# The recurrence's stream product on the pool engine, the key table and the Gram products in halves

## The chip, the cores and the metric

The kernel runs on one core of a Trainium2 chip. The metric is device time in microseconds (us): three runs of the kernel before gave 683.63, 684.37 and 684.96 us, with a median of 684.37. Its engines are named as in the profile: PE multiplies matrices (PEld is its weight load), DVE is the vector engine, ACT the scalar engine, POOL the general engine, and SP issues transfers.

## The reference, cut to what matters

The program is one decoder layer on a batch of 4 sequences of 1024 tokens. The part that is changed is the recurrence at its start; for each sequence and each token:

```python
xz = einsum('btd,ed->bte', x, Win);  xi, z = split(xz, 2)        # 512 channels each
lam = exp(-8 * softplus(omega) * sigmoid(xi @ Wl.T + bl))         # the decay
v = xi @ Wv.T + bv
def step(h_prev, (x_t, v_t, lam_t)):
    vh = sum(v_t * h_prev);  vv = sum(v_t * v_t)
    Qh = h_prev - 2.0 * v_t * (vh / vv)                            # a reflection
    h = lam_t * Qh + (1.0 - lam_t) * x_t
    return h, h
attn = (silu(z) * h) @ Wout.T
```

After it come a layer norm, an alignment of a second input to the tokens by dynamic time warping, another layer norm, a product with a matrix built from a sparse spectrum, and a last layer norm. They are not touched.

## The kernel before, in words

The step is a chain over time, so the kernel takes the tokens in 8 groups of 128 for all 4 sequences at once, and each group in 4 chunks of 32 tokens (`NCH` = 4, `L` = 32). The 512 channels lie on 128 partitions in 4 column blocks. A chunk of one tensor is then 128 partitions by 512 numbers (4 blocks, 4 sequences, 32 tokens), and a group is 128 by 2048, all in float32.

For each group the kernel makes, ahead of time:
- `lam`, `V` and `X`: the decay, v and the input, by matmuls on PE (L201) that ACT brings into SBUF (L401 and L407, L414, L479);
- `S`: running sums of `lam` by a scan on DVE (L580), and `Ex` and the second form of `S`, by exponentials on ACT (L446, L473);
- `U` = `Ex` times `V` (L595, by chunks) and the table `KB`. Its first part is `V` times `S` (L601, by chunks, counted on the semaphore `s_kb`). Its second part is `X`, after `X` was multiplied by `lam` minus 1 (L615, by chunks), times `S` (L620, one instruction for the whole group);
- `V` times `lam`, written over `V` (L606, one instruction for the whole group); the steps below call it the stream's product with its decay;
- the Gram products (L227): 64 small matmuls of `U` with `KB`, 16 for each chunk. All 64 waited for the full count on `s_kb`;
- from the Gram products a triangular 32 by 32 inverse per chunk and sequence, by doubling. It starts on DVE with L630 and goes to L653, and then runs through four levels, in each of which PE (L242, L251), ACT (L419) and DVE (L660 to L670) hand over to each other.

Then the chain of the group runs over its 4 chunks. In each chunk PE makes two small products (L259, L267), and DVE three instructions: `E` = `V` times a PSUM row (L688), `E` minus `X` (L692), and the scan that gives the states `H` (L694). While the chain of group g runs on DVE, the tables of group g+1 are made between its steps: this order is written out by hand in `body` and `makes`. PE has its own handwritten order, in which single matmuls of L201 stand between the small products (`stream`), and POOL has no work in the recurrence at all. The tables have two buffers for `lam`, `V` and `X` (even and odd groups), one for the others. Groups 1 to 6 are made inside loops, group 0 ahead of them and group 7 behind them. In the code `g` is the group whose chain runs, and `G` = g + 1 the one whose tables are made.

Of the kernel before, what the change touches and what calls it, by code (L numbers as in the profile page):

```python
# [18 lines left out]
NCH = 4  # L19
# [42 lines left out]
def recurrence_stage(nc, sems, dram, HG, X1, ahead, cst):  # L62
# [8 lines left out]
    with ExitStack() as ctx:  # L71
# [118 lines left out]
        def _(te):  # L190
# [27 lines left out]
                    last.then_inc(pe[kind], 1)  # L218

            def gram(G, par):  # L220
                te.wait_ge(s_kb, (NCH + 1) * (G + 1))
                te.wait_ge(s_u, NCH * (G + 1))
                for n in range(NCH):
                    for c in range(CT):
                        for b in range(B):
                            s = (n * CT + c) * B + b
                            last = te.matmul(GR[L * b:L * b + L, 2 * L * n:2 * L * (n + 1)], U[:, s, :],  # L227
                                             KB[:, s, :, :], start=(c == 0), stop=(c == CT - 1))
                last.then_inc(pe_gram, 1)
# [159 lines left out]
        def _(act):  # L389
# [133 lines left out]

            group_loop(act, body)

        @program_of("vector")
        def _(dve):
            consts = [(idle, 0.0), (E, 0.0), (lam[0], 0.0), (lam[1], 0.0), (S, 0.0), (keep, 1.0), (Sd, 0.0)]
# [71 lines left out]
                    dve.wait_ge(pe_gram, G)  # L600
                dve.tensor_tensor(KB[:, chunk(n), 0, :], V[par][:, chunk(n), :], S[:, chunk(n), 0:L], ALU.mult).then_inc(s_kb, 1)  # L601

            def make_a(G, par):
                dve.wait_ge(s_lam, CT * (G + 1))
                dve.wait_ge(s_kb, (NCH + 1) * G + NCH)
                dve.tensor_tensor(V[par][:, :, :], V[par][:, :, :], lam[par][:, :, 1:L1], ALU.mult).then_inc(s_a, 1)  # L606

            def make_b(G, par, i):
                own = chunk(i)
                dve.wait_ge(ev["x"], CT * (G + 1))  # L610
# [5 lines left out]
                                         ALU.subtract, ALU.mult).then_inc(s_nb, 1)  # L616

            def make_kb(G, par):
                dve.wait_ge(s_nb, NCH * (G + 1))
                dve.tensor_tensor(KB[:, :, 1, :], X[par][:, :, :], S[:, :, 1:L1], ALU.mult).then_inc(s_kb, 1)  # L620

            def mask(k):
                return tri[:, k, :].unsqueeze(1).broadcast_to([P, NCH, L])
# [58 lines left out]
            def chain_end(g, par, n):  # L682
                q = NCH * g + n
                h1 = H[n]
                s0 = n * CB
                dve.wait_ge(pe_p, q + 1)
                p_all = CP[:, 0:P].rearrange("p (b l) -> p b l", b=B).unsqueeze(1).broadcast_to([P, CT, B, L])
                dve.tensor_tensor(E[:, :, 1:L1].rearrange("p (c b) l -> p c b l", c=CT),  # L688
                                  V[par][:, s0:s0 + CB, :].rearrange("p (c b) l -> p c b l", c=CT), p_all,
                                  ALU.mult).then_inc(s_e, 1)  # L690
                dve.wait_ge(s_e, 3 * q + 2)
                dve.tensor_tensor(E[:, :, 1:L1], E[:, :, 1:L1], X[par][:, s0:s0 + CB, :], ALU.subtract).then_inc(s_e, 1)  # L692
                dve.wait_ge(s_e, 3 * q + 3)
                dve.tensor_tensor_scan(h1[:, :, :].rearrange("p s l -> p (s l)"), flat(lam[par], n),  # L694
                                       E[:, :, :].rearrange("p s l -> p (s l)"), 0.0, ALU.mult, ALU.add).then_inc(s_h, 1)
# [29 lines left out]
            def body(g, par, do_chain, do_vx, do_zl):  # L725
                nxt = 1 - par

                def makes(n, after):

                    if n == 1 and not after:  # L730
                        make_u(g + 1, nxt, 0)
                    if n == 1 and after:
                        make_u(g + 1, nxt, 1)
                        make_k(g + 1, nxt, 0)
                    if n == 2 and not after:
                        make_k(g + 1, nxt, 1)
                        make_k(g + 1, nxt, 2)
                    if n == 2 and after:
                        make_u(g + 1, nxt, 2)
                        make_k(g + 1, nxt, 3)  # L740
                    if n == 3 and not after:
                        make_b(g + 1, nxt, 0)
                        make_b(g + 1, nxt, 1)
                    if n == 3 and after:
                        make_u(g + 1, nxt, 3)
                        make_b(g + 1, nxt, 2)

                before_last = do_vx and not do_zl
                if do_chain:
                    chain_end(g, par, 0)  # L750
                for n in range(1, NCH):
                    if do_vx:
                        makes(n, False)
                    elif do_chain:
                        gate(g, n - 1)
                    if do_chain:
                        chain_start(g, par, n)
                    if do_vx:
                        makes(n, True)
                    else:  # L760
                        if n == 1:
                            inverse(4)
                            moments(6)
                        if n == 2:
                            moments(7)
                        if n == 3:
                            inverse(6)
                            moments(8)
                    if do_chain:
                        chain_end(g, par, n)  # L770
                if not do_vx:
                    moments(9)
                if do_vx:
                    make_b(g + 1, nxt, 3)
                    make_kb(g + 1, nxt)
                    make_a(g + 1, nxt)
                    if before_last:
                        moments(0, 1)
                    t_start(g + 1, nxt)

                for n in range(NCH):
                    if do_zl:
                        prefix(g + 2, par, n)
                    if before_last:
                        if n == 0:
                            inverse(0)
                        if n in (1, 2):
                            moments(n + 1)
                        if n == 3:
                            inverse(2)  # L790
                    if do_chain and do_vx and n < NCH - 1:
                        gate(g, n)
                    if do_vx:
                        if n == NCH - 1:
                            chain_start(g + 1, nxt, 0)
                        level(g + 1, nxt, n)
                if before_last:
                    moments(4, 5)
                if do_chain:
                    gate(g, NCH - 1)  # L800
                    dve.wait_ge(s_g, NCH * (g + 1))
                if not do_vx:
                    inverse(8)
# [1214 lines left out]
def build_program(nc, dram):  # L2018
    with ExitStack() as ctx:
# [15 lines left out]
        with ExitStack() as sems:  # L2035
            rec, done = recurrence_stage(nc, sems, dram, HG, X1, ahead, cst)
            Zd = ctx.enter_context(nc.sbuf_tensor("Zd", [P, 2, CPITCH], F32))
            general = general_recurrence_stage(nc, sems, dram, HG, X1, ahead, cst, done)
            Cs = ctx.enter_context(nc.sbuf_tensor("Cs", [P, PARTS, B, D], BF16))
            Cr = ctx.enter_context(nc.sbuf_tensor("Cr", [P, B + 1, D], BF16))  # L2040
            turn = {"eyeb": ctx.enter_context(nc.sbuf_tensor("eyeb", [P, P], BF16)),
                    "eye2": ctx.enter_context(nc.sbuf_tensor("eye2", [P, P], BF16)),
                    "flip": ctx.enter_context(nc.sbuf_tensor("flip", [P, P], BF16)),
                    "meet": ctx.enter_context(nc.sbuf_tensor("meet", [P, 2, W, L], F32)),
                    "unit": ctx.enter_context(nc.sbuf_tensor("unit", [P, 2, L], BF16)),
                    "inside": ctx.enter_context(nc.sbuf_tensor("inside", [P, 2, W - 1, L], BF16)),
                    "ones": ctx.enter_context(nc.sbuf_tensor("ones_b", [P, P], BF16))}
            project = project_and_distance_stage(nc, sems, dram, HG, X1, Zd, Cs, Cr, turn, ahead, cst, done)

            block = sems.enter_context(nc.Block())  # L2050

            @block.sync
            def _(sp):
                rec["sync"](sp)
                general["sync"](sp)
                project["sync"](sp)

            @block.gpsimd
            def _(pool):
                project["gpsimd"](pool)  # L2060

            @block.tensor
            def _(te):
                rec["tensor"](te)
                general["tensor"](te)
                project["tensor"](te)

            @block.scalar
            def _(act):
                rec["scalar"](act)  # L2070
                general["scalar"](act)
                project["scalar"](act)

            @block.vector
            def _(dve):
                rec["vector"](dve)
                general["vector"](dve)
                project["vector"](dve)
# [102 lines left out]
```

## Time and profile before

| | before |
|---|---|
| median of three runs | 684.37 us |
| the profiled execution, its own time | 687.67 us |
| its span, first to last instruction | 685.9 us |
| mean granted TensorE clock | 0.888 |
| PE busy | 593.5 us (87%) |
| DVE busy | 569.6 us (83%) |
| ACT busy | 348.2 us (51%) |
| POOL busy | 11.3 us (2%), 26 instructions |

The recurrence takes the first 393 us of the span. In it a group takes about 41.6 us. In the stretch from 197 to 239 us, which is about one group, PE is busy for 40.20 of 42 us, DVE for 38.20, ACT for 23.75 and POOL for none, and the granted clock is 1.00, the 2.4 GHz level. The time of a row is its start from the first instruction of the span and then its length, both in microseconds. Instructions of an engine that follow each other on one line are merged into a row with a count. A matmul in float32 shows as two records.

### The profile page before, as it was taken

The page shows a single profiled execution, that of the slowest core. Times are in us where ns is not written, and L with a number is a line of the kernel's source. Part 1 is how long each engine was busy: PE and PEld are TensorE (multiplying, and loading weights), DVE is VectorE, ACT ScalarE, POOL GpSimd, SP SyncE. Part 2 cuts the span into 40 slices and gives each one's busy share as a digit, 9 for nine tenths or more (in the row PEclk, how much of TensorE's full clock was granted, in tenths as well). Part 3 has the DMA queues.
Part 4 walks back from the last instruction along what each step waited for, and adds up shares of the span by engine and source line. Part 5 has one row for each costly group of instructions (what it writes and reads, how often), then busy time and mean ns, then how long its engine had stood idle before and what let it go on. Part 6 is the DMA issues. An engine that isn't in the chain of part 4 may idle for free. (4 is left out here: it accounts for less than half of the span.)

```text
span 685.9 us, 24092 instructions
## 1 busy us (share of the span) xinstructions
PE 593.5 (87%) x10078; PEld 361.7 (53%) x10078; DVE 569.6 (83%) x1828; ACT 348.2 (51%) x786; POOL 11.3 (2%) x26
## 2 busy tenths in 40 slices
PE   9999999999999999999888799996677744758996
PEld 3434435444444444444366677776665423546885
DVE  4257798998989989899887879877899988888995
ACT  2375664647456464564701265562124141855897
POOL 0000000000000000000000040000001000000000
PEclk9999999999999999999989999997558555555999
DMA  9001010000101002000220120002000000000113
GB/s 296 22 1 33 2 32 3 5 26 0 31 0 31 0 0 67 0 31 0 84 73 2 64 53 2 4 2 82 4 5 0 2 2 3 4 3 2 62 62 124
DMA packets 22759, 20.91 MB, mean 30 GB/s; under 512 B 1114, under 2 KB 20885, under 8 KB 22677
## 3 DMA queue, kind: packets, MB, share of 16 engines
q1 hardware_dynamic: 22677, 19.77, 9.2%
q8 instruction: 57, 0.93, 0.5%
q14 instruction: 25, 0.20, 0.1%
HBM read 15.58 MB, written 4.19 MB: 29 GB/s over the span
## 5 line engine op out<-in xcount | busy, mean ns | idle before, releaser
L201 PE MATMUL bank<-x_all 128*128 (+1 forms) x512 | 251.1, 614 | 2.7 <-ACT X L479 1.2
L201 PEld LDWEIGHTS bank<-x_all 128*128 128x128 f32 x512 | 87.1, 189 | 75.3 <-issue 62.6
L1221 PE MATMUL b_bank<-wout,HG 128*128 128x256 f32 x176 | 45.0, 400 | 0.9 <-ACT x_all L462 0.9
L396 ACT ACTIVATE HG<-bank 128x512 f32 (+1 forms) x32 | 19.0, 594 | 48.5 <-PE bank L201 48.5
L580 DVE TENSOR_TENSOR_SCAN S<-keep,lam 128x528 f32<-128x528 f32 x32 | 39.9, 1255 | 2.0 <-DVE St L653 1.2
L1556 PE MATMUL c_bank<-tri,Zd 32*32 32x32 f32 x1472 | 29.8, 252 | 13.3 <-issue 11.5
L694 DVE TENSOR_TENSOR_SCAN H<-lam,E 128x528 f32<-128x528 f32 x32 | 40.2, 1257 | 1.1
L1603 PE MATMUL c_bank<-unit,Zd 32*32 32x32 bf16 x616 | 20.8, 193 | 23.3 <-DVE Zd L1836 19.8
L1556 PEld LDWEIGHTS c_bank<-tri,Zd 32*32 32x32 f32 x1472 | 28.2, 174 | 15.7 <-issue 15.7
L1796 DVE TENSOR_TENSOR_SCAN HG<-HG 128x65 f32<-128x65 f32 x92 | 32.5, 354 | 4.5 <-ACT HG L1710 1.1
L1221 PEld LDWEIGHTS b_bank<-wout,HG 128*128 128x128 f32 x176 | 32.6, 195 | 6.7 <-issue 1.1
L1836 DVE TENSOR_TENSOR_SCAN Zd<-F,Zd 128x65 bf16<-128x65 bf16 x93 | 32.8, 353 | 4.1 <-ACT F L1699 0.8
L233 PEld LDWEIGHTS bank<-idle 128*32 128x32 bf16 x76 | 7.0, 92 | 54.2 <-ACT Ym L419 23.3
L1939 PE MATMUL d_bank<-Mf,x2T 128*128 128x256 f32 x128 | 32.9, 379 | 0.0
L1603 PEld LDWEIGHTS c_bank<-unit,Zd 32*32 32x32 bf16 x616 | 13.3, 97 | 31.4 <-DVE Zd L1836 24.0
L414 ACT ACTIVATE V<-bank,bias 128x512 f32<-128x512 f32 x32 | 20.8, 677 | 17.4 <-PE bank L201 17.4
L419 ACT ACTIVATE Ym<-bank 128x128 f32<-128x128 f32 x32 | 8.9, 278 | 38.9 <-PE bank L242 38.9
L439 ACT ACT_TABLE_LOAD x22 | 28.2, 1283 | 0.4
L407 ACT ACTIVATE lam<-bank,bias 128x384 f32<-128x384 f32 (+1 forms) x36 | 15.9, 477 | 22.8 <-PE bank L201 15.4
L259 PEld LDWEIGHTS bank<-H,x_all 128*32 128x32 f32 x1024 | 11.8, 111 | 26.8 <-DVE H L694 23.7
L479 ACT ACTIVATE X<-bank 128x512 f32<-128x512 f32 x32 | 17.0, 587 | 16.4 <-PE bank L201 16.4
L660 DVE TENSOR_TENSOR gm<-bank,tri 128x128 f32<-128x128 f32 x32 | 9.3, 292 | 18.7 <-PE bank L251 18.7
(250 smaller groups left out, 1278.4 us busy)
## 6 DMA issues: line engine op xcount, KB each, us to landing
x_all<-in_x_t SPq DMA_DIRECT2D x16, 256.0 KB, 3.2
x_all<-in_x_tok SPq DMA_DIRECT2D x8, 512.0 KB, 4.3
out_y<-x_all SPq DMA_DIRECT2D x7, 512.0 KB, 2.9
HG<-in_wlv_t SPq DMA_DIRECT2D x2, 1024.0 KB, 9.3
x_all<-in_win_t SPq DMA_DIRECT2D x2, 512.0 KB, 6.9
ctxT<-in_ctx_t SPq DMA_DIRECT2D x1, 616.0 KB, 5.5
HG<-in_win SPq DMA_DIRECT2D x1, 512.0 KB, 5.8
wout<-in_wout_t SPq DMA_DIRECT2D x1, 512.0 KB, 8.7
```

The lines of the kernel that those rows point to most:

```text
L201: return te.matmul(PJ[c][:, :], lhs, xT[:, at(par), k].rearrange("p o b t -> p (o b) t"), start=(k == 0), stop=(k == KD - 1))
L396: act.activation(HG[:, c, :, bass.ds(G * GT, GT)], PJ[c][:, :].rearrange("p (b t) -> p b t", b=B), ACT.Silu).then_inc(ev["z"], 1)
L414: act.activation(seg(V[par], c), bank_view(c), ACT.Identity, bias=bias[:, 1, c:c + 1]).then_inc(ev["v"], 1)
L439: act.activation(tab[:, i:i + 1], cst["eps"][:, 0:1], function)
L580: dve.tensor_tensor_scan(flat(S, n), keep[:, :, :].rearrange("p s l -> p (s l)"), flat(lam[par], n), 0.0, ALU.mult, ALU.add).then_inc(s_sc ...
L694: dve.tensor_tensor_scan(h1[:, :, :].rearrange("p s l -> p (s l)"), flat(lam[par], n), E[:, :, :].rearrange("p s l -> p (s l)"), 0.0, ALU. ...
L1221: last = te.matmul(PO[n % 2][:, 0:D], token_tile(HG[:, c], i), wout[:, c, :], start=(c == 0), stop=(c == CT - 1))
L1556: last = te.matmul(turned[i % 2][q, at:at + CW], src, cst["tri"][q, 0, :], start=True, stop=True)
L1603: te.matmul(out, E[q, k, m], plus, start=True, stop=False)
L1796: dve.tensor_tensor_scan(R[:, k + 1, 1:RW], M[:, k % RING, :], Dk[:, k, :], R[:, k + 1, 0:1], ALU.min, ALU.add).then_inc(s_row, 1)
L1836: dve.tensor_tensor_scan(S[:, k, 1:TW], F[:, k, 0:LC + 1], E[:, k, 0:LC + 1], S[:, k, 0:1], ALU.add, ALU.mult).then_inc(s_path, 1)
L1939: last = te.matmul(PF[j % 4][:, 0:D], x2T[:, j % 4, k, :], Mf[:, k, :], start=False, stop=(k == KD - 1))
```

## The change

`V` times `lam` moves from DVE to POOL. There it is four instructions, one for each chunk. POOL waits for the group's decay, for the first part of `KB` and for `U`, since both read `V` before it is written over. DVE now waits for POOL's four, once for each group, at the first chunk of the chain. The second part of `KB` is made by two instructions on DVE, of two chunks each. The Gram products wait at chunks 0 and 2 for the half that they read, and not at the start for all.

```diff
             def gram(G, par):
-                te.wait_ge(s_kb, (NCH + 1) * (G + 1))
                 te.wait_ge(s_u, NCH * (G + 1))
                 for n in range(NCH):
+                    if n % 2 == 0:
+                        te.wait_ge(s_kb, (NCH + 2) * G + NCH + 1 + n // 2)
                     for c in range(CT):
...
+        @program_of("gpsimd")
+        def _(pool):
+            def body(g, par, do_chain, do_vx, do_zl):
+
+                if do_vx:
+                    G, nxt = g + 1, 1 - par
+                    pool.wait_ge(s_lam, CT * (G + 1))
+                    pool.wait_ge(s_kb, (NCH + 2) * G + NCH)
+                    pool.wait_ge(s_u, NCH * (G + 1))
+                    for n in range(NCH):
+                        own = slice(CB * n, CB * (n + 1))
+                        pool.tensor_tensor(V[nxt][:, own, :], V[nxt][:, own, :], lam[nxt][:, own, 1:L1], ALU.mult).then_inc(s_a, 1)
+
+            group_loop(pool, body)
...
-            def make_a(G, par):
-                dve.wait_ge(s_lam, CT * (G + 1))
-                dve.wait_ge(s_kb, (NCH + 1) * G + NCH)
-                dve.tensor_tensor(V[par][:, :, :], V[par][:, :, :], lam[par][:, :, 1:L1], ALU.mult).then_inc(s_a, 1)
-
...
             def make_kb(G, par):
+
                 dve.wait_ge(s_nb, NCH * (G + 1))
-                dve.tensor_tensor(KB[:, :, 1, :], X[par][:, :, :], S[:, :, 1:L1], ALU.mult).then_inc(s_kb, 1)
+                for half in range(2):
+                    own = slice(2 * CB * half, 2 * CB * (half + 1))
+                    dve.tensor_tensor(KB[:, own, 1, :], X[par][:, own, :], S[:, own, 1:L1], ALU.mult).then_inc(s_kb, 1)
...
                 dve.wait_ge(pe_p, q + 1)
+                if n == 0:
+                    dve.wait_ge(s_a, NCH * (g + 1))
...
                     make_b(g + 1, nxt, 3)
                     make_kb(g + 1, nxt)
-                    make_a(g + 1, nxt)
...
             def _(pool):
+                rec["gpsimd"](pool)
                 project["gpsimd"](pool)
```

DVE's queue at the end of a group's four chunk steps, from the last scan of the states (`H`) to the first instruction of the triangular inverse (`gm`), before:

```order
L694 SCALAR_TENSOR_TENSOR H<-lam,E 128x528 [waits s_e]
L615 SCALAR_TENSOR_TENSOR X<-lam,X 128x512 [waits s_lam,ev_x]
L620 TENSOR_TENSOR KB<-X,S 128x64x32 [waits s_nb]
L605 ISA [waits s_lam]
L606 TENSOR_TENSOR V<-V,lam 128x2048 [waits s_kb]
L630 TENSOR_TENSOR gm<-bank,tri 128x256 [waits pe_gram]
```

and the same place in DVE's queue now:

```order
L710 SCALAR_TENSOR_TENSOR H<-lam,E 128x528 [waits s_e]
L626 SCALAR_TENSOR_TENSOR X<-lam,X 128x512 [waits s_lam,ev_x]
L634 TENSOR_TENSOR KB<-X,S 128x32x32 [waits s_nb]
L634 TENSOR_TENSOR KB<-X,S 128x32x32
L644 TENSOR_TENSOR gm<-bank,tri 128x256 [waits pe_gram]
```

The product over `V` is gone from this queue and `KB`'s second part stands in it twice, with half the columns each.

PE's queue around the Gram products of one group (the matmuls that read `KB`), before:

```order
L201 MATMUL bank<-x_all 128x512 [waits ev_l]
L201 MATMUL bank<-x_all 128x512
L221 REGISTER_ALU
L227 MATMUL bank<-KB,x_all 32x64 [waits s_u,s_kb]
L227 MATMUL bank<-KB,x_all 32x64 x63
L259 MATMUL bank<-H,x_all 32x1 [waits s_h]
```

and now:

```order
L201 MATMUL bank<-x_all 128x512 [waits ev_l]
L201 MATMUL bank<-x_all 128x512
L224 ISA [waits s_u]
L228 MATMUL bank<-KB,x_all 32x64 [waits s_kb]
L228 MATMUL bank<-KB,x_all 32x64 x31
L224 REGISTER_ALU
L228 MATMUL bank<-KB,x_all 32x64 [waits s_kb]
L228 MATMUL bank<-KB,x_all 32x64 x31
L260 MATMUL bank<-H,x_all 32x1 [waits s_h]
```

The 64 matmuls keep their order and their place behind the two of L201; a second wait stands in the middle of them.

## Rows read from the trace of the kernel before

**Rows 1.** One line: the key table's second part, its count, length and who waited
```profile
L620 DVE TENSOR_TENSOR KB<-X,S x8: 2291/2291/2291, 56.6 to 348.7; 128x2048 f32<-128x2048 f32 x8
...
  PE bank L227: 3.4, 7
```
**Rows 2.** Timeline of DVE, one group: start us, length us, engine, line, op, out<-in
```profile
220.04 0.68 DVE L595 TENSOR_TENSOR x_all<-Ex,V 128x512 f32<-128x512 f32 x1
220.64 0.68 DVE L615 SCALAR_TENSOR_TENSOR X<-lam,X 128x512 f32<-128x512 f32 x1
221.24 0.68 DVE L688 TENSOR_TENSOR E<-V,bank 128x512 f32<-128x512 f32 x1
221.96 0.69 DVE L692 TENSOR_TENSOR E<-E,X 128x512 f32<-128x512 f32 x1
222.68 1.26 DVE L694 TENSOR_TENSOR_SCAN H<-lam,E 128x528 f32<-128x528 f32 x1
223.86 0.67 DVE L615 SCALAR_TENSOR_TENSOR X<-lam,X 128x512 f32<-128x512 f32 x1
224.56 2.29 DVE L620 TENSOR_TENSOR KB<-X,S 128x2048 f32<-128x2048 f32 x1
226.77 2.28 DVE L606 TENSOR_TENSOR V<-V,lam 128x2048 f32<-128x2048 f32 x1
228.97 0.42 DVE L630 TENSOR_TENSOR gm<-bank,tri 128x256 f32<-128x256 f32 x1
```
**Rows 3.** Timeline of PE, the same group; in brackets idle before and who ended it
```profile
224.39 1.98 PE L201 MATMUL bank<-x_all 128*128 x4 [0.18 <-ACT lam L407]
226.90 1.99 PE L227 MATMUL bank<-KB,x_all 128*32 128x64 f32 x128 [0.53 <-DVE KB L620]
229.09 2.84 PE L201 MATMUL bank<-x_all 128*128 x6
```
**Rows 4.** Timeline of one DVE instruction with half of L620's columns
```profile
408.89 1.22 DVE L1333 TENSOR_TENSOR cf<-cf,Cs 128x1024 f32<-128x1024 f32 x1
```
**Rows 5.** Timelines of PE and DVE, group 0
```profile
59.83 0.59 PE L201 MATMUL bank<-x_all 128*128 128x512 f32 x1
60.35 1.99 PE L227 MATMUL bank<-KB,x_all 128*32 128x64 f32 x128
62.42 0.42 DVE L630 TENSOR_TENSOR gm<-bank,tri 128x256 f32<-128x256 f32 x1 [1.28 <-PE bank L227]
```
**Rows 6.** Timeline of PE, group 7
```profile
351.05 1.99 PE L227 MATMUL bank<-KB,x_all 128*32 128x64 f32 x128 [0.23 <-DVE KB L620]
355.19 0.20 PE L259 MATMUL bank<-H,x_all 128*32 128x1 f32 x2 [1.90 <-issue]
```
**Rows 7.** Timeline of POOL, its two-input instructions
```profile
397.99 1.02 POOL L1201 TENSOR_TENSOR inside<-tri,wave 128x480 bf16<-128x480 f32 x1
398.98 1.09 POOL L1203 TENSOR_TENSOR meet<-tri,wave 128x512 f32<-128x512 f32 x1
400.03 1.05 POOL L1204 TENSOR_TENSOR meet<-tri,wave 128x512 f32<-128x512 f32 x1
...
526.89 0.69 POOL L1533 TENSOR_TENSOR Mf<-Mf,eye 128x128 f32<-128x128 f32 x1 [56.76 <-ACT Mf L1721]
```
**Rows 8.** Timeline of DVE beside these instructions of POOL
```profile
398.27 0.89 DVE L1375 TENSOR_SCALAR x_all<-x_all,mv,rs 128x256 f32<-128x256 f32 x1
400.12 0.42 DVE L1363 TENSOR_TENSOR x_all<-x_all,b_bank 128x256 f32<-128x256 f32 x1 [0.96 <-PE b_bank L1221]
...
526.05 1.22 DVE L1780 TENSOR_TENSOR up<-HG 128x1024 bf16<-128x1024 f32 x1
527.19 0.54 DVE L1796 TENSOR_TENSOR_SCAN HG<-HG 128x65 f32<-128x65 f32 x1
```
**Rows 9.** Two lines of DVE: ns of the shortest, median and longest instruction
```profile
L1375 DVE TENSOR_SCALAR x_all<-x_all,mv,rs x22: 411/414/891, 396.0 to 460.5; 128x256 f32<-128x256 f32 x22
L1796 DVE TENSOR_TENSOR_SCAN HG<-HG x92: 345/352/544, 471.1 to 548.3; 128x65 f32<-128x65 f32 x92
```

## The prediction, on record before the changed kernel ran

> **What bounds the kernel now.** I read the page first: in the recurrence PE and DVE are both busy nearly all the time and POOL is empty, so the engine to be relieved is really loaded and the engine that is to help is free. The question is then which wait ends last where the moved work stood. For that I read the line of the key table's second part: it is made 8 times, 2.29 us each, and PE's Gram products waited for it 7 times, 3.4 us in all, about 0.49 each [rows 1]. Then the timelines of DVE and PE in one group, side by side. DVE ends KB at 224.56 + 2.29 = 226.85, PE starts the Gram products at 226.90 and ends them at 228.89, and DVE starts gm, which reads them, at 228.97, 0.08 later [rows 2, 3]. Between KB and gm DVE makes V times lam, which is followed by gm at 228.97 as well. So this product costs DVE 2.28 us of busy time, but it lies almost exactly beside the Gram products: taking it away alone moves gm by nothing. What holds gm is the scan of H (end 223.94), X (end 224.53), KB (2.29), Gram products (1.99).
>
> **The change part by part.**
>
> V times lam off DVE: worth 0 for gm, as just said. After it DVE only idles longer before gm.
>
> KB and the Gram products in halves: the first half is 1024 columns, 1.22 us in the nearest row [rows 4], so it ends at 225.78; the second starts 1.14 after the first did (two DVE instructions without a wait between them overlap by 0.08, as L620 and L606 do) and ends at 226.92. PE isn't free at 225.78: in its queue the two matmuls of L201 stand ahead, which wait for ACT's lam and end at 226.37 [rows 3]. Records of successive matmuls overlap by 0.07 (in group 0, where nothing is waited for, the same kind of row ends at 60.42 and the Gram products start at 60.35 [rows 5]). So the first half starts at 226.30, takes 1.00, and the second, ready at 226.97, finds its data waiting: the Gram products start 226.90 - 226.30 = 0.60 earlier, and gm, since DVE is free by then, 0.60 earlier too. The matmuls behind them on PE (229.09) start earlier by the same, so all of the group moves. By itself that is 6 x 0.60 = 3.6 us over groups 1 to 6. In group 0 the Gram products already start when PE gets to them [rows 5]: 0. In group 7 PE waited only 0.23 [rows 6]: 0.2 to 0.3. Sum without a price: 3.9 us. The extra wait in the middle of the Gram products and DVE's wait for POOL ahead of the chain I cost at 0.1 in all: both are satisfied early, since the chain that needs POOL's work starts only behind the whole inverse. If they weren't covered, each would be a few hundredths per group.
>
> V times lam on POOL: a 128x512 product of two SBUF tensors is 1.09 and 1.05 us there, and the second starts 1.05 after the first [rows 7]. I take 1.05, four of them 4.2 us per group. POOL may start when U's last chunk is done, 220.04 + 0.68 = 220.72 [rows 2]. If POOL's work were beside DVE's at no price, nobody would see it. The trace of before has no POOL work in the recurrence, but it has a few places where both engines run, and they speak against that. The scan L1796 takes 352 ns in the median of 92, and 544 once, the one at 527.19 [rows 9, 8]: it lies beside POOL's product, which had itself been held up. That product, 128 columns, was issued at 526.89, while DVE's L1780 ran to 527.27; it ended at 527.58, 0.31 after L1780, and the scan ended at 527.73, 0.15 after the product. L1375 takes 414 ns in the median and 891 at 398.27, ending at 399.16, 0.15 after POOL's product that ended at 399.01 [rows 7 to 9]. So in both rows the two engines took turns by whole instructions, in the order in which they came. The DVE instruction at 400.12, whose second input is in PSUM, took its usual 0.42 beside a product of POOL: that kind isn't held. In the Trainium skill, "SBUF — State Buffer", section "Who interferes with whom", a vector instruction with two SBUF inputs and a POOL instruction that reads SBUF exclude each other for the whole instruction, and whichever is first blocks the other. The trace agrees, with the 544 ns and 891 ns above, and on the PSUM input with the 0.42. By that rule the sum is the one that follows; without it, it is the first rival's, 680.6.
>
> Here nearly all that DVE does from 220.7 to gm has two SBUF inputs: X, E minus X, the scan, X, KB, KB; only L688 reads PSUM [rows 2]. From the rows a held DVE instruction ends later than POOL's by its own length less 0.20 (0.352 - 0.15). Taking turns, one group then runs:
> - X ends 221.32. POOL's first: 221.32 to 222.37, L688 beside it. E minus X (0.69) ends 222.37 + 0.49 = 222.86, late by 0.21.
> - POOL's second: to 223.91. The scan (1.26) ends 224.97, late by 1.03.
> - POOL's third: to 226.02. X (0.67) ends 226.49, late by 1.96.
> - POOL's fourth: to 227.54. KB's first half (1.22) ends 228.56, late by 2.78; the second 1.14 later, 229.70.
> PE's own matmuls are late by the scan's 1.03 and ready at 227.33, so the Gram products now wait for KB: first half 228.61 to 229.6, second from 229.75 to 230.75, gm at 230.83. Before it was 228.97: the group is 1.86 us longer, 2.46 of price less the 0.60.
>
> Groups 1 to 6: 6 x 1.86 = 11.2. Group 7: the same scan, X and KB, Gram products late by 1.9; the 1.90 of PE idle that shows behind them isn't a wait for data [rows 6], so I take all 1.9. Group 0: DVE had 1.4 us of room there, PE being last; the same turns end the second half of KB at 61.68 and gm comes at 62.8 in place of 62.42 [rows 5]: 0.4. The sum is 11.2 + 1.9 + 0.4 + 0.1 = 13.6 us. Against the profiled execution (687.67, of which 685.9 span) that is 701.3. The profiled one lies 3.3 above the median of the runs; set on the median, 684.37 + 13.6 = 698.0.
>
> The bounds of the price. From below: POOL's work costs nobody anything, a gain is left (0 per group). From above: a held instruction runs its full length after POOL's (nothing of it overlaps): 0.2 more at each of four turns, 0.8 per group and 5.6 in all, 703.6. I take the middle value since both held rows show the 0.15.
>
> **The rivals.**
>
> *No contention: faster.* POOL's reads don't hold these instructions; the group is 0.60 shorter. For it: only a handful of DVE instructions beside POOL's are in the trace, the held scan is 65 columns, and four POOL products among full-size DVE work weren't seen. Against: both long rows are the longest of 92 and 22. 684.37 - 3.9 + 0.1 = 680.6. It decides from the point where POOL's four products hold DVE for less than 0.60 per group together, a quarter of the 2.46 worked out.
>
> *POOL is put off instead of DVE: about the same, a little slower.* If DVE's back-to-back instructions keep what they hold, POOL gets in at gaps: its first product beside L688 (E minus X late by 0.21), the others from KB's end at 227.1 on, one beside the wait for the Gram products and gm, one or two among DVE's small dependent steps before the inverse, at some 0.7 together. 0.21 - 0.60 + 0.7 = 0.3 per group, 2.2 in all: 686.6. Against it: POOL's product in the trace got its turn right behind L1780, although DVE's scan had already been issued at 527.19 [rows 7, 8].
>
> *POOL slower still.* The two products of the row repeat one operand's values, by the code; with two full ones, or when it is held, POOL could take 1.3 each. 0.25 more at each of four turns: 1 per group, 7 in all: 705.
>
> **How the numbers follow.** Turns as worked out 0.62; POOL put off 0.14; no contention 0.14; POOL slower still 0.10. The predicted time is the first's, 698.0. The range reaches down over the case in which POOL is put off, 685.5, and up to the bound with full lengths, 704.0; outside are no contention and most of the last, a little under 2 in 10. From 0.2% on (1.4 us), about what a measurement of this kernel tells from no change, the case of a POOL that is put off may land within: faster 0.14, same 0.06, slower 0.80.
>
> **What would show each step.** In the changed kernel's profile: POOL's four products from about 221 in each group, with gaps between them where they are held; the scan of H in the fourth chunk longer than its 1.26 (near 2.3), and E minus X, X and KB's first half above their 0.69, 0.67 and 1.22 in the same chunk, while the first three chunks keep their lengths; L688 at 0.68. The Gram products in two blocks, the second behind KB's second half; gm some 0.08 behind it; PE's wait for KB above 0.53. The distance from one group's KB to the next near 43.4 us in place of 41.5. The prediction is wrong if these lengths stay as they were: then the distance is 40.9 and the sum is the rival's.

## The result and the profile after

The changed kernel takes 699.64 us (four runs, 699.21 to 700.47) against 684.66 for the kernel before (four runs): a ratio of 1.0225, 95% interval 1.0203 to 1.0247, or 15.0 us slower. The prediction was 698.0 us, with a range of 685.5 to 704.0.

The page of the changed kernel, parts 1 and 5. A row of part 5 is line, engine, operation, names, count, busy time and mean length of one, then idle time before it and who ended it:

```profile
PE 593.1 (85%) x10078; PEld 361.0 (52%) x10078; DVE 576.0 (83%) x1828; ACT 347.8 (50%) x786; POOL 66.4 (10%) x58
...
L538 POOL TENSOR_TENSOR V<-V,lam 128x512 f32<-128x512 f32 x32 | 54.5, 1732 | 308.9 <-DVE x_all L611 308.9
L710 DVE TENSOR_TENSOR_SCAN H<-lam,E 128x528 f32<-128x528 f32 x32 | 46.2, 1445 | 1.1
L626 DVE SCALAR_TENSOR_TENSOR X<-lam,X 128x512 f32<-128x512 f32 x32 | 28.4, 911 | 0.3 <-DVE H L623 0.3
L634 DVE TENSOR_TENSOR KB<-X,S 128x1024 f32<-128x1024 f32 x16 | 26.7, 1708 | 0.3
```

DVE lost 18 us of work (8 products of 2.28) and is still busy for 576.0 us, 6.4 more than before. The scans of H have a mean of 1445 ns; before all of them were 1.26 us like the one in [rows 2]. POOL's products, 1.05 in [rows 7], have a mean of 1.73.

The same group on DVE, in order of time (compare [rows 2]):

```profile
225.94 0.68 DVE L611 TENSOR_TENSOR x_all<-Ex,V 128x512 f32<-128x512 f32 x1
226.54 0.68 DVE L626 SCALAR_TENSOR_TENSOR X<-lam,X 128x512 f32<-128x512 f32 x1
227.14 0.68 DVE L704 TENSOR_TENSOR E<-V,bank 128x512 f32<-128x512 f32 x1
227.85 0.95 DVE L708 TENSOR_TENSOR E<-E,X 128x512 f32<-128x512 f32 x1
228.84 2.12 DVE L710 TENSOR_TENSOR_SCAN H<-lam,E 128x528 f32<-128x528 f32 x1
230.88 1.60 DVE L626 SCALAR_TENSOR_TENSOR X<-lam,X 128x512 f32<-128x512 f32 x1
232.51 2.09 DVE L634 TENSOR_TENSOR KB<-X,S 128x1024 f32<-128x1024 f32 x1
...
236.96 0.42 DVE L644 TENSOR_TENSOR gm<-bank,tri 128x256 f32<-128x256 f32 x1 [1.22 <-PE bank L228]
```

and POOL and PE beside it (compare [rows 3]):

```profile
226.76 1.49 POOL L538 TENSOR_TENSOR V<-V,lam 128x512 f32<-128x512 f32 x1 [36.82 <-DVE x_all L611]
228.22 1.62 POOL L538 TENSOR_TENSOR V<-V,lam 128x512 f32<-128x512 f32 x1
229.81 2.12 POOL L538 TENSOR_TENSOR V<-V,lam 128x512 f32<-128x512 f32 x1
231.89 1.62 POOL L538 TENSOR_TENSOR V<-V,lam 128x512 f32<-128x512 f32 x1
...
231.41 1.98 PE L201 MATMUL bank<-x_all 128*128 x4 [1.30 <-ACT lam L408]
234.65 2.23 PE L228 MATMUL bank<-KB,x_all 128*32 128x64 f32 x128 [1.26 <-DVE KB L634]
```

Read the ends. X ends at 227.22 and POOL's first product 1.03 later, at 228.25; E minus X ends 0.55 after that. POOL's second ends 1.04 after E minus X, at 229.84, and the scan 1.12 after that. The third ends 0.97 after the scan, and X 0.55 after it. The fourth ends 1.03 after X, at 233.51, and the first half of KB 1.09 after that. That is one instruction of POOL and one of DVE in turn, four times. L704, which reads PSUM, keeps its 0.68 beside a product of POOL. DVE's instruction for the last chunk of U starts 5.90 later than in [rows 2]; gm would then stand at 234.87 and stands at 236.96: the group is 2.09 us longer. From gm of group 1 to gm of group 6 (106.13 to 324.08) a group takes 43.59 us, before (104.44 to 312.01) 41.51.

### The profile page after: what moved, and what is told of

Its sections match the earlier page's. It is cut to its first block and busy times, and to the rows that moved or that the text cites. A ratio compares the mean times of both kernels' runs of the same rounds, so it can differ in the third digit from the quotient of the medians.

```text
span 697.9 us, 24150 instructions
## 1 busy us (share of the span) xinstructions
PE 593.1 (85%) x10078; PEld 361.0 (52%) x10078; DVE 576.0 (83%) x1828; ACT 347.8 (50%) x786; POOL 66.4 (10%) x58
## 5 line engine op out<-in xcount | busy, mean ns | idle before, releaser
L201 PE MATMUL bank<-x_all 128*128 (+1 forms) x512 | 251.2, 614 | 9.4 <-ACT lam L408 7.8
L201 PEld LDWEIGHTS bank<-x_all 128*128 128x128 f32 x512 | 87.1, 189 | 82.0 <-issue 62.6
L538 POOL TENSOR_TENSOR V<-V,lam 128x512 f32<-128x512 f32 x32 | 54.5, 1732 | 308.9 <-DVE x_all L611 308.9
L710 DVE TENSOR_TENSOR_SCAN H<-lam,E 128x528 f32<-128x528 f32 x32 | 46.2, 1445 | 1.1
L626 DVE SCALAR_TENSOR_TENSOR X<-lam,X 128x512 f32<-128x512 f32 x32 | 28.4, 911 | 0.3 <-DVE H L623 0.3
L634 DVE TENSOR_TENSOR KB<-X,S 128x1024 f32<-128x1024 f32 x16 | 26.7, 1708 | 0.3
```

The costliest lines, as they stand in the source:

```text
L201: return te.matmul(PJ[c][:, :], lhs, xT[:, at(par), k].rearrange("p o b t -> p (o b) t"), start=(k == 0), stop=(k == KD - 1))
L538: pool.tensor_tensor(V[nxt][:, own, :], V[nxt][:, own, :], lam[nxt][:, own, 1:L1], ALU.mult).then_inc(s_a, 1)
L626: dve.scalar_tensor_tensor(X[par][:, own, :], lam[par][:, own, 1:L1], 1.0, X[par][:, own, :], ALU.subtract, ALU.mult).then_inc(s_nb, 1)
```

## The experiments

The distance from gm to gm measures most of them best, since the rest of the program hardly touches it. Where a group's length is given, it is the mean from gm of group 1 to gm of group 6. Times are medians; the kernel before ran beside them at 684.45 to 684.60.

**The kernel before, once more.** The profiled execution shown of before lay 3 us above the median, so the same kernel ran as if it were another.

> The kernel before, unchanged, run as if it were another. Its ratio should be 1.000; its profile shows how long the recurrence and the rest take in an execution near the median, since the one shown of before lay 3 us above it. If the recurrence ends at about 389 us here, the halves alone (391.2) cost what their runs say; if at 391, their 1.8 us are in no place of the recurrence.

684.32 us, ratio 0.9991 (0.9978 to 1.0005), a group 41.51 us again. The profiled execution has a span of 683.0 and its recurrence ends at 390.7, in place of 685.9 and 393.3. So a group's length is the same in both. The start of the program differs by 1.2 us (gm of group 0 at 61.24 and 62.42), and the stretch from gm of group 7 to the end of the recurrence by 1.4 (37.91 and 39.29). I take this one where ends are compared.

**The halves alone.** V times lam on DVE as before, one instruction behind the second half; POOL empty:

```diff
+            def make_a(G, par):
+                dve.wait_ge(s_lam, CT * (G + 1))
+                dve.wait_ge(s_kb, (NCH + 2) * G + NCH)
+                dve.tensor_tensor(V[par][:, :, :], V[par][:, :, :], lam[par][:, :, 1:L1], ALU.mult).then_inc(s_a, 1)
...
                     make_kb(g + 1, nxt)
+                    make_a(g + 1, nxt)
...
-                rec["gpsimd"](pool)
```

> The halves of the key table and of the Gram products alone; V times lam stays on DVE as one instruction behind the second half. My theory (the product on DVE lies exactly beside the Gram products, and then becomes what holds gm): the product starts at 226.84 in the time of the group shown of before and gm at 229.04 in place of 228.97, 0.4 us slower in all, 685. Rival (the halves are worth their 0.60 per group whatever else DVE does): 681.

```profile
224.48 2.36 DVE L639 TENSOR_TENSOR KB<-X,S 128x1024 f32<-128x1024 f32 x2
226.75 2.28 DVE L632 TENSOR_TENSOR V<-V,lam 128x2048 f32<-128x2048 f32 x1
228.96 0.42 DVE L649 TENSOR_TENSOR gm<-bank,tri 128x256 f32<-128x256 f32 x1
```

In these rows of DVE gm stands directly behind V times lam and waits for nothing else. A group takes 41.59 us, 0.08 more than before, where 0.07 was worked out. The halves save nothing while V times lam is DVE's and stands there. The whole ran at 686.48, ratio 1.003 (1.0016 to 1.0045), more than the group explains, so it ran again:

> The halves alone once more, V times lam on DVE in one instruction. The first time it ran 0.3% above before, where 0.1% was worked out. 685.0 if the rest was noise between builds and runs; 686.5 again if there is a cost that the group's timeline (41.59 us in place of 41.51) doesn't show.

686.37 us, ratio 1.0033 (1.0017 to 1.0049). It is not noise. In its first profile the recurrence ends at 391.05, 0.3 behind the kernel before run again, and 1.4 us more lie in the stages after it, which have the same instructions. There the distance grows in five steps of 0.2 to 0.4 us between 490 and 635 us, in both profiles at the same instructions. Three are an idle of 0.3 us ahead of a scan of DVE, whose cause isn't shown. Two are waits for PE, whose granted clock is lower in the 3 us before them (0.64 and 0.67 in place of 1.00 and 0.74). Other kernels show such differences too, smaller ones: differences of a microsecond between whole kernels are therefore not read here as differences of the recurrence.

**The halves with no product at all.** V times lam is left out:

> The halves, and V times lam left out on every engine (this part of the computation is not done). It shows what the change could give at no price. My theory: gm comes 0.60 earlier in groups 1 to 6 and 0.3 in group 7 at most, so 684.7 - 3.9 = 680.8, a distance from gm to gm of 40.9 us, and the scan of H at 1.26 everywhere. Rival (the chip loses more to something else in the change, as the second wait inside the Gram products): 683 or more.

```profile
222.25 2.36 DVE L634 TENSOR_TENSOR KB<-X,S 128x1024 f32<-128x1024 f32 x2
226.06 0.42 DVE L644 TENSOR_TENSOR gm<-bank,tri 128x256 f32<-128x256 f32 x1 [1.45 <-PE bank L228]
...
222.08 1.98 PE L201 MATMUL bank<-x_all 128*128 x4 [0.18 <-ACT lam L408]
224.00 1.99 PE L228 MATMUL bank<-KB,x_all 128*32 128x64 f32 x128
```

680.78 us, ratio 0.9951 (0.9935 to 0.9967), a group 40.92 us: the 0.59 per group that the halves were worth, seen. In group 7 more came than was expected: gm stands 40.80 us behind gm of group 6, before 41.98, so 1.18 less, where 0.3 at most was worked out (the reason is given under group 7 below). The Gram products start behind L201 with no wait, and the wait in their middle costs nothing (1.99 for all, as before). It is the most that the change could have given, and the price of POOL in the change is then 43.59 - 40.92 = 2.67 us per group.

**POOL alone.** The change without the halves:

```diff
...
-                for half in range(2):
-                    own = slice(2 * CB * half, 2 * CB * (half + 1))
-                    dve.tensor_tensor(KB[:, own, 1, :], X[par][:, own, :], S[:, own, 1:L1], ALU.mult).then_inc(s_kb, 1)
+                dve.tensor_tensor(KB[:, :, 1, :], X[par][:, :, :], S[:, :, 1:L1], ALU.mult).then_inc(s_kb, 1)
```

The Gram products again wait at their start for the whole table.

> V times lam on POOL as in the change, but the key table's second part in one instruction and the Gram products waiting for all of it. My theory: the same four turns, the table ends 2.15 behind POOL's last, then 1.99 of Gram products: gm 0.8 later than in the change in each of seven groups, 699.6 + 5.5 = 705. Rival (the halves themselves cost, and POOL alone would be harmless): below 690.

706.79 us, ratio 1.0334 (1.0306 to 1.0362), a group 44.39 us: 0.80 more than in the change, as worked out. So POOL is the whole loss, and the halves give back 0.8 of it. The time is 1.8 above the 705 expected, and that lies in group 7: from gm of group 6 to gm of group 7 it is 45.73 us, in the change 43.17. There PE had idled 4.91 us for KB, and its Gram products took 3.64 in place of 1.99 at a granted clock of 0.50, the 1.2 GHz level.

**Half of the work on POOL.** Chunks 0 and 1 of V times lam; 2 and 3 are left out:

> As the change, but POOL makes only the first two chunks of V times lam; the other two are left out of the computation. Turns by whole instructions: E minus X late by 0.27, the scan by 0.85 more, and X and the key table at their own lengths (0.67 and 1.22); gm 0.52 later than before, 684.7 + 6 x 0.52 = 688. If the price were in proportion to POOL's work (half of the 15 us): 692. If POOL slowed DVE evenly for as long as it runs, X and the table would be a little longer too.

```profile
222.46 0.96 DVE L708 TENSOR_TENSOR E<-E,X 128x512 f32<-128x512 f32 x1
223.45 2.11 DVE L710 TENSOR_TENSOR_SCAN H<-lam,E 128x528 f32<-128x528 f32 x1
225.49 0.66 DVE L626 SCALAR_TENSOR_TENSOR X<-lam,X 128x512 f32<-128x512 f32 x1
226.18 2.36 DVE L634 TENSOR_TENSOR KB<-X,S 128x1024 f32<-128x1024 f32 x2
```

687.77 us, ratio 1.0055 (1.0038 to 1.0072), a group 42.01 us, 0.50 above before. Two products of POOL hold two instructions of DVE, in the order in which they come, and what follows has its own length again. Half of POOL's work costs 1.09 us of the 2.67. E minus X reads neither `V` nor `lam` and is held all the same, so the hold doesn't come from both engines using one tensor.

**One instruction of POOL for all of it.** Does the turn belong to the instruction, or to smaller pieces?

```diff
-                    for n in range(NCH):
-                        own = slice(CB * n, CB * (n + 1))
-                        pool.tensor_tensor(V[nxt][:, own, :], V[nxt][:, own, :], lam[nxt][:, own, 1:L1], ALU.mult).then_inc(s_a, 1)
+                    pool.tensor_tensor(V[nxt][:, :, :], V[nxt][:, :, :], lam[nxt][:, :, 1:L1], ALU.mult).then_inc(s_a, 1)
```

> As the change, but POOL makes V times lam in one instruction of 2048 columns, some 4.2 us. If the turn is a whole instruction: E minus X is held once, for about 3.4 us, the scan and all behind it keep their lengths, gm 0.7 later than in the change, 703. If the two engines take turns in smaller pieces than an instruction, several DVE instructions are stretched as in the change or less, and the time is 700 or below.

```profile
231.09 4.47 POOL L536 TENSOR_TENSOR V<-V,lam 128x2048 f32<-128x2048 f32 x1 [39.66 <-DVE x_all L609]
...
232.18 3.93 DVE L706 TENSOR_TENSOR E<-E,X 128x512 f32<-128x512 f32 x1
236.14 1.26 DVE L708 TENSOR_TENSOR_SCAN H<-lam,E 128x528 f32<-128x528 f32 x1
...
238.02 2.36 DVE L632 TENSOR_TENSOR KB<-X,S 128x1024 f32<-128x1024 f32 x2
244.52 0.42 DVE L642 TENSOR_TENSOR gm<-bank,tri 128x256 f32<-128x256 f32 x1 [4.14 <-PE bank L228]
```

E minus X, 0.69 by itself, takes 3.93 and ends 0.55 behind POOL's instruction; nothing after it is stretched. So the turn is a whole instruction, even one of 4.47 us. On this the theory was right. The time was not: 714.21 us, ratio 1.0452 (1.0428 to 1.0476), against 703. DVE's wait for the Gram products of 4.14 us shows where the rest went. The table by stretches of that place (us in the stretch, busy us of PE, PEld, DVE, ACT, POOL with counts, and then the granted clock of PE as a share of 2.4 GHz):

```profile
232.00:236.00 4.00, 2.43 (x6) 0.76 (x4) 3.97 (x2) 0.59 (x1) 3.56 (x1) 1.00 0.01 2
236.00:239.00 3.00, 1.14 (x2) 0.63 (x3) 2.93 (x4) 1.55 (x5) 0.00 (x0) 0.61 0.00 0
239.00:241.00 2.00, 2.00 (x4) 0.54 (x2) 1.38 (x2) 1.42 (x2) 0.00 (x0) 0.50 0.00 0
241.00:243.00 2.00, 2.00 (x57) 1.44 (x60) 0.00 (x0) 0.60 (x1) 0.00 (x0) 0.50 0.00 0
```

PE had idled 3.42 us for lam, which waits for the scan behind the held instruction, and came back at 1.2 GHz: its four records of L201 took 3.78 in place of 1.98 and the Gram products 2.88 in place of 1.99. That is 2.7 us beside the hold, and this group takes 46.83 us. Three other groups, whose mean granted clock is 1.00, take 44.14 to 44.27: the hold alone, 0.6 above the change. In the change the granted clock is 1.00 from gm of group 0 to gm of group 6, so nothing of this is in the loss of those groups.

**POOL that only writes.** In place of the products a single column's product and four times zeros over 128x512 of Ex; V times lam is left out:

```diff
...
+                    pool.tensor_tensor(tiny[:, 0:1], lam[nxt][:, 0, 1:2], lam[nxt][:, 0, 1:2], ALU.mult).then_inc(s_a, 1)
                     for n in range(NCH):
-                        own = slice(CB * n, CB * (n + 1))
-                        pool.tensor_tensor(V[nxt][:, own, :], V[nxt][:, own, :], lam[nxt][:, own, 1:L1], ALU.mult).then_inc(s_a, 1)
+                        pool.memset(Ex[:, CB * n:CB * (n + 1), :], 0.0).then_inc(s_a, 1)
...
```

ACT, which makes the next group's Ex, waits for the zeros.

> As the change, but V times lam is left out of the computation, and POOL, released by the same waits, makes one product of a single column and then writes zeros four times over 128x512 of Ex, which nobody needs any more: work that only writes SBUF, about 2 us from 0.1 behind U's last chunk, so beside E minus X and the scan. If it is POOL's reading that holds DVE: these keep 0.69 and 1.26, and the time is that without any product, 681. If any POOL instruction on SBUF holds a DVE instruction with two SBUF inputs: E minus X and the scan are longer, by 0.5 or more together, 684 or more.

```profile
218.54 1.92 POOL L540 MEMSET Ex<- 128x512 f32 x4
...
219.18 0.69 DVE L710 TENSOR_TENSOR E<-E,X 128x512 f32<-128x512 f32 x1
219.91 1.26 DVE L712 TENSOR_TENSOR_SCAN H<-lam,E 128x528 f32<-128x528 f32 x1
```

681.11 us, ratio 0.9957 (0.9938 to 0.9977), a group 40.89 us, as with nothing on POOL. The zeros run from 218.54 to 220.46 beside E minus X and the scan, and these keep their lengths. No DVE instruction from gm of group 0 to gm of group 7 is longer than with no product by more than 0.01 us. So a POOL instruction that only writes SBUF doesn't hold DVE. The products read it as well, and that is what is left as the cause.

**POOL later.** It waits for both halves of the table, so it starts in DVE's wait for the Gram products:

```diff
-                    pool.wait_ge(s_kb, (NCH + 2) * G + NCH)
+                    pool.wait_ge(s_kb, (NCH + 2) * (G + 1))
```

> As the change, but POOL waits for both halves of the key table, so it starts while DVE waits for the Gram products. Turns by whole instructions: the first two of POOL's products lie beside that wait, gm (whose second input is in PSUM) and the reduction, at no price; the third and fourth hold the two-input steps of the inverse, 1.1 us together; 1.1 - 0.6 = 0.5 per group, 688, with 692 if the small one-input steps are held as well. Rival (POOL beside DVE costs the same wherever it is put): 699.6.

```profile
229.60 1.20 POOL L538 TENSOR_TENSOR V<-V,lam 128x512 f32<-128x512 f32 x1 [37.79 <-DVE KB L634]
230.75 1.19 POOL L538 TENSOR_TENSOR V<-V,lam 128x512 f32<-128x512 f32 x1
231.88 1.19 POOL L538 TENSOR_TENSOR V<-V,lam 128x512 f32<-128x512 f32 x1
233.01 1.19 POOL L538 TENSOR_TENSOR V<-V,lam 128x512 f32<-128x512 f32 x1
...
230.97 0.42 DVE L644 TENSOR_TENSOR gm<-bank,tri 128x256 f32<-128x256 f32 x1 [1.45 <-PE bank L228]
231.43 0.42 DVE L646 TENSOR_REDUCE vc<-gm 128x8 f32<-128x256 f32 x1
232.10 1.00 DVE L655 TENSOR_SCALAR w<-w 128x4 f32<-128x4 f32 x1
...
233.39 0.96 DVE L659 TENSOR_TENSOR N<-N,w 128x128 f32<-128x128 f32 x1
```

692.41 us, ratio 1.0126 (1.0091 to 1.0162), a group 42.37 us: the 692 of the second case. The first two products lie beside the wait, gm and the reduction at no price. The third holds a tensor_scalar of four columns (L655), 1.00 for 0.17, and the fourth the product N times w, 0.96 for 0.29. The first of these has a single SBUF tensor, as the L1375 of [rows 8] had. The Trainium skill, "SBUF — State Buffer", section "Who interferes with whom", names copy, cast and tensor_scalar as instructions that can enter a mode with two ports and then exclude POOL as well; the two tensor_scalar rows agree, and the reduction beside POOL at 0.42 agrees with that page's "never contends" for it. POOL by itself is 1.19 with a start every 1.13, a little above the 1.05 that I took.

**DVE makes it, in its waits.** The halves, V times lam by chunks on DVE: two beside the Gram products, one each in the waits of the third and fourth level; POOL empty:

```diff
...
                     make_kb(g + 1, nxt)
+                    make_a(g + 1, nxt, 0)
+                    make_a(g + 1, nxt, 1)
...
                         if n == NCH - 1:
                             chain_start(g + 1, nxt, 0)
+                        if n >= NCH - 2:
+                            make_a(g + 1, nxt, n)
```

> The halves, and V times lam on DVE by chunks: two behind the second half of the key table, beside the Gram products (ready 228.04 where gm comes at 228.37), one in the wait of 0.36 in the third level of the inverse, one in the wait of 0.69 in the fourth. POOL has nothing. My theory: 0.60 less 0.24 for the third level, 0.36 gained per group, 682.3. Rival (the levels' waits are not free, a chunk in them costs its 0.6): 0.6 - 1.2, 688.

```profile
225.71 1.29 DVE L633 TENSOR_TENSOR V<-V,lam 128x512 f32<-128x512 f32 x2
227.25 0.42 DVE L650 TENSOR_TENSOR gm<-bank,tri 128x256 f32<-128x256 f32 x1 [0.25 <-PE bank L228]
```

682.16 us, ratio 0.997 (0.9957 to 0.9984), a group 41.08 us. The first two chunks leave 0.25 of the wait over. It is faster than both kernels, by 2.3 us (0.3%) on the one before and 17.5 on the changed one, with the same amount of work on DVE as before.

The third chunk in the second step of the chain, in place of the third level:

```diff
                 dve.tensor_copy(E[:, :, 0:1], h0[:, :, L:L1]).then_inc(s_e, 1)
+                if n == 1:
+                    make_a(g, par, 2)
...
```

> The halves, and V times lam on DVE by chunks: two beside the Gram products, the fourth in the wait of 0.69 in the fourth level of the inverse, the third in the wait of the second chain step for PE (0.39, behind which a wait of 0.24 for ACT takes up the rest). All four are covered, so the group is as long as with no product at all, 40.9 us: 681. Rival (the second chain step holds what follows it): 682.2 or more, as with the third chunk in the third level.

682.48 us, ratio 0.9974 (0.996 to 0.9988), a group 41.01 us, 0.09 above the 40.92 with no product and 0.07 below the last one, and 1.5 above the 681 expected for the whole. Its recurrence ends at 386.4, like that with no product (386.5) and 1.4 before the last one's 387.8, but 1.1 of that lies ahead of gm of group 0. Its later stages took 1.0 us longer in the profiled executions (293.1 and 292.1 from there to the end of the span), and the whole is no faster. So the third chunk's new place is worth 0.07 us per group at most, and differences like that of the later stages stay open.

**POOL in that wait.** Chunks 0 and 1 on POOL, released by the second half of the table; 2 and 3 on DVE where the last kernel has chunks 2 and 3:

> The halves; V times lam in two chunks on POOL, released by the second half of the key table, so beside DVE's wait for the Gram products, gm and the reduction, none of which has two SBUF inputs; the other two chunks on DVE, in the chain step and in the fourth level. If only the place decides and not that POOL works at all: no DVE instruction is longer, 681. If POOL's work costs DVE wherever it is: 685 or more.

684.1 us, ratio 0.9984 (0.9969 to 0.9999). A group takes 41.07 us, nearly what it takes with POOL empty (41.01), and no DVE instruction from gm of group 0 to gm of group 7 is longer than with no product by more than 0.01 us. So POOL costs nothing where DVE waits or does work that isn't held, and it gains nothing over DVE there either. The whole was expected at 681. In the profiled execution 1.1 us of the difference lies between gm of group 6 and gm of group 7 (42.49 against 41.38 in the last kernel), and it is not POOL's. PE's matmuls ahead of the Gram products of group 7, here first and then in the last kernel:

```profile
344.42 3.35 PE L285 MATMUL bank<-wout,HG 128*128 128x256 f32 x8
...
341.99 1.89 PE L285 MATMUL bank<-wout,HG 128*128 128x256 f32 x8
```

From 341 to 346 us the granted clock is 0.50 here and 1.00 there, and the Gram products start at 349.00 with PE busy up to them, while POOL starts at 348.14. So it is PE's clock, at 1.2 GHz, that makes gm of group 7 late. Both profiled executions of the kernel before show a stretch at 0.50 in group 7 too, at other places (346 to 348 and 344 to 348 us); what sets its place isn't shown. The rest of the 3 us stays open.

## Why the prediction was right, and where it missed

*V times lam lies exactly beside the Gram products: right in groups 1 to 6, wrong in group 7.* With it in place the halves move a group by 0.08 us; with it gone, by -0.59 (0.60 worked out). For group 7 see below.

*Four turns by whole instructions in order of arrival: right*, in the profile after and in four experiments: half the work gives two turns, one long instruction gives one long hold, work that only writes gives none, and two products put in a wait cost nothing. Of the rivals, "no contention" and "POOL is put off" fall on the scan's 2.12 us; "POOL slower still" is true by a little, 1.13 from start to start in place of 1.05, but in the turns its products end 1.03, 1.04 and 0.97 after DVE's.

*The size of a turn: a little low.* I took a held instruction to end 0.49 (E minus X), 1.06 (scan) and 0.47 (X) behind POOL's. They end 0.55, 1.12 and 0.55 behind it, and KB's first half 1.09 in place of 1.02. That is most of what this term lacked: 1.86 us worked out for a group, 2.06 measured, so 12.4 in place of 11.2 us from gm of group 0 to gm of group 6.

*Group 0: right in kind.* From the start of PE's long row of matmuls to gm 11.48 us in place of 10.85: 0.63, where 0.4 was worked out.

*Group 7: the step failed.* I took V times lam on DVE as worth nothing for gm in every group, and the 1.9 us by which the Gram products would be late as gm's delay. But in the last group DVE has two pairs of layer-norm instructions between V times lam and gm. Before:

```profile
350.91 2.28 DVE L606 TENSOR_TENSOR V<-V,lam 128x2048 f32<-128x2048 f32 x1
353.11 0.75 DVE L712 BATCH_NORM_STATS2 a_st<-bank 128x6 f32<-128x256 f32 x2
...
354.00 0.39 DVE L630 TENSOR_TENSOR gm<-bank,tri 128x256 f32<-128x256 f32 x1
```

and after:

```profile
367.25 0.42 DVE L644 TENSOR_TENSOR gm<-bank,tri 128x256 f32<-128x256 f32 x1 [0.34 <-PE bank L228]
```

Before, the Gram products ended at 353.04 [rows 6], and gm came 0.96 later, behind V times lam and the four small instructions. In the kernel before run again they ended 0.9 later, at a lower granted clock ahead of them, and gm stood at the same distance all the same: it was DVE that held it. After, DVE waits 0.34 for the Gram products, which are late by 2.1, and gm follows at once. So taking V times lam off DVE gained most of a microsecond there, and gm is late by 1.2 and not by 1.9: 43.17 us behind gm of group 6, and 41.99 and 41.98 in the two profiles of before. With the halves and no product it is 40.80, 1.18 less than before, where the prediction had 0.2 to 0.3.

From gm of group 6 to the start of the next stage it is 80.89 us after (324.08 to 404.97), and 79.89 in the kernel before run again (310.83 to 390.72) or 81.28 in the profile first shown (312.01 to 393.29). The two differ behind gm of group 7, where in the first one PE's granted clock is 0.50 from 356 to 358 us. Against the one near the median the loss is 1.0 us.

The terms after the result, against the kernel before run again, are 12.4 + 0.6 + 1.0 = 14.0 us of the 15.0 that the medians are apart. In these two profiles, whose spans differ by 14.9, the start of the program makes 0.2 more and the later stages 0.6, for no reason found here. That the forecast came within 1.6 us is in part luck: the turns of groups 1 to 6 were taken too small by 1.2 us in all and group 7 too large by 0.9, and the two errors nearly cancel.

## What to carry to other kernels

Work that moves to POOL is not beside DVE's work only because the two are different engines. If POOL reads SBUF, look at what DVE does in that stretch: in these runs each instruction of DVE with two SBUF tensors was held there until the POOL instruction that came first had ended, and on a chain that sets the end this is paid in full. Before moving an instruction off a busy engine, look for whom the next instruction waits: here the product stood in a wait, so taking it away, with the halves, was worth 0.6 us per group (1.2 in the last one), and cutting it into chunks that fit DVE's own waits had most of that (0.43) without POOL. And look at the last turn of a repeated stage by itself: here it had instructions in that place that the others don't have.

## What the runs showed of the hardware that I had not expected

- One product of POOL of 4.47 us makes a DVE instruction of 0.69 us take 3.93: the long instruction wasn't interrupted.
- A tensor_scalar of four columns is held until POOL's product ends, as a large product is (1.00 us for its 0.17).
- After 3.42 us of idle PE came back at the 1.2 GHz level, which nearly doubled the time of its next matmuls (3.78 for 1.98 us); after idles of 1.30 and 1.26 close together it did not.
- The same kernel, profiled twice, has the 1.2 GHz stretches of group 7 at different places, and the time from there to the end of the recurrence differs by 1.4 us (37.91 and 39.29).
- Two kernels with the same instructions in their last stages differ there by 1.3 to 1.4 us, in two profiles of the one; what sets most of it stayed open.
